# Four graph layers on one core: the row sums of the head attention inverted batch by batch, their spreading moved to DMAs, the projection's bias added by the matmul

## The chip, the cores and the metric

The program runs on one core of one Trainium2 chip. The metric is device time in microseconds (us). Three timed runs of the kernel before took 4028.14, 4030.9 and 4032.5 us; the median is 4030.9. The engines are TensorE (PE, with PEld for its weight loads), VectorE (DVE), ScalarE (ACT), GpSimd (POOL) and SyncE (SP), which only issues DMAs here. All synchronisation is by semaphores written out in the kernel.

## The reference, cut to what matters

Eight batches of 2048 nodes with 128 features pass through four graph layers, each as `x = x + layer(relu(layernorm(x)))`. The change touches the end of layer 1 (attention with four heads) and what prepares layer 2 (mean over neighbours):

```
out = einsum('bhnm,bhmd->bhnd', softmax(scores), v)      # layer 1, four heads of 32
x   = x + (out reshaped to [b, n, 128] @ W_o + b_o)
h   = relu(layernorm(x))                                 # layer 2
agg = (mask @ h) / deg
x   = x + relu(h @ W_self + b_self + agg @ W_neigh + b_neigh)
```

## The kernel before

Each stage of the program is one block in which every engine runs its own instruction list. Two stages matter.

**Head attention** (`head_attention`) loops over the eight batches. A batch has 128 steps `g`, eight chunks of 16; in a step PE forms the scores of 128 keys against 512 queries for two heads (`sc_ps`), then the scores whose maxima the chunk after next will need (`mx_ps`, two buffers), then the weighted sum of a step three earlier (`o_ps`). ACT takes the exponential, POOL multiplies it by the adjacency mask in three steps of four, DVE in the fourth (`g % 4 == 1`). DVE also reduces each `mx_ps` to maxima (`slot`). PE's pair of matmuls for one `mx_ps` waits until DVE is done with the pair two before (L1049). The sum over keys comes out of the same matmul as one more row, and SP stores the unnormalised rows to `heads_t` and the sums to `sums` in HBM (L1012, L1014), both per chunk.

**Output projection** (`nodes2`) first loads all sums of the eight batches (`all_sums`, 128x512), inverts them (L1352) and writes them back. Then it runs one turn per batch. `divide(b)`: PE spreads the four rows of reciprocals over 128 partitions by a matmul with a 0/1 matrix `sel`, in four quarters of 512 nodes (L1411, into `ry_ps`, two banks), and DVE multiplies `ot`, the unnormalised heads, by each quarter (L1320). `first(b)`: PE multiplies by `W_o` (L1419, into the same two banks), DVE adds `x1b`, that is x plus bias as POOL has formed it (L1303), into `x2` (L1329), takes statistics (L1333) and combines them; POOL forms the inverse root (L101) and DVE the shift (L94, `norm_shift`). ACT normalises to `hn` (L1377). `second(b)`: PE transposes `hn` (L1426), ACT keeps it (L1382), PE multiplies by both weights of layer 2 (L1439), ACT and DVE split the results into the half-precision `g` (L1392, L1348) and `own` (L1349). Each engine interleaves batches: DVE and PE do `divide(b+1)` and `first(b+1)` before `second(b)`, and DVE's shift stands between the two halves of `second(b)`.

There is one buffer each of `ot`, `rz`, `x1`, `x2`, `g` and `own`. The additions into `x2` of a batch wait until the batch before has been stored (`x2_stored`) and normalised (`normed`). SP issues the loads and stores in one written order; an issue that waits for a semaphore holds all that stand behind it.

Of the kernel before, what the change touches and what calls it, by code (L numbers as in the profile page):

```python
# [17 lines left out]
P = 128  # L18
# [886 lines left out]

def head_attention(nc, io, keep):
# [20 lines left out]
    with ExitStack() as stack:  # L927
# [19 lines left out]
        o_kept, o_stored = s.sem("o_kept"), [s.sem(f"o_stored{k}") for k in range(2)]  # L947
        block = s.block()
# [47 lines left out]
        def _(sp):  # L996
# [41 lines left out]
            sp.wait_ge(shift_placed, 32 * (CHUNKS * B + 1))  # L1038

# [69 lines left out]
        def _(dve):  # L1109
# [89 lines left out]
def nodes2(nc, io, keep):  # L1199
# [6 lines left out]
    with ExitStack() as stack:  # L1206
        s = Scope(nc, stack, "p2")
        ot = s.sb("ot", [P, N])
        all_sums = s.sb("all_sums", [P, BANK])
        rz = s.sb("rz", [HEADS, N])  # L1210
        sel = s.sb("sel", [HEADS, HEADS, HD])
        x1 = s.sb("x1", [P, T, F])
        x1b = s.sb("x1b", [P, T, F])
# [7 lines left out]
        bo, bs, bn = s.sb("bo", [P, F]), s.sb("bs", [P, F]), s.sb("bn", [P, F])  # L1221
        bias = s.sb("bias", [P, T, F])
# [6 lines left out]
        weights_in, consts_ready, sel_ready, bias_ready = (s.sem("weights_in"), s.sem("consts_ready"), s.sem("sel_ready"),  # L1229
                                                           s.sem("bias_ready"))  # L1230
        heads_loaded, x1_loaded = s.sem("heads_loaded"), s.sem("x1_loaded")
        spread, divided, y_done, x1b_done, x2_done = (s.sem("spread"), s.sem("divided"), s.sem("y_done"),
                                                               s.sem("x1b_done"), s.sem("x2_done"))
# [6 lines left out]
        PAIRS = T // 2  # L1240

        @block.sync
        def _(sp):
            sp.dma_start(wo[:], io["L1_gnn_W_o"][:]).then_inc(weights_in, 16)
            sp.dma_start(wns[:, 0:F], io["L2_gnn_W_neigh"][:]).then_inc(weights_in, 16)
            sp.dma_start(wns[:, F:2 * F], io["L2_gnn_W_self"][:]).then_inc(weights_in, 16)
            for buf, m in ((bo, "L1_gnn_b_o"), (bs, "L2_gnn_b_self"), (bn, "L2_gnn_b_neigh")):
                sp.dma_start(buf[:], io[m][0:1, :].partition_broadcast(P)).then_inc(weights_in, 16)

            def load(b):  # L1250
                sp.wait_ge(x1b_done, b)
                sp.dma_start(flat(x1[:]), node_tiles(io["x1"], b)).then_inc(x1_loaded, 16)
                sp.wait_ge(spread, CH * b)
                sp.dma_start(rz[:], io["sums"][bass.ds(b, 1)].rearrange("one p n -> p (one n)")).then_inc(heads_loaded, 16)
                sp.wait_ge(y_done, CH * b)
                sp.dma_start(ot[:], io["heads_t"][bass.ds(b, 1)].rearrange("one p n -> p (one n)")).then_inc(heads_loaded, 16)
# [12 lines left out]


            across = io["sums"].rearrange("b h (c n) -> (b h c) n", n=BANK)
            sp.dma_start(all_sums[:], across).then_inc(sums_loaded, 16)
            sp.wait_ge(rz_done, 1)
            sp.dma_start(across, all_sums[:]).then_inc(rz_stored, 16)
            sp.wait_ge(rz_stored, 16)
            load(0)
            load(1)
            store_x2(0)
# [4 lines left out]
            store_x2(B - 1)  # L1283
            store(B - 2)
            store(B - 1)
# [5 lines left out]
        def _(pool):  # L1291
            nc.gpsimd.memset(minus_half[:], -0.5).then_inc(consts_ready, 1)
            nc.gpsimd.memset(sel[:], 1.0).then_inc(sel_ready, 1)
            pool.wait_ge(sel_ready, 1)
            nc.gpsimd.affine_select(out=sel[:], in_=sel[:], compare_op=ALU.is_equal, fill=0.0, base=0,
                                    pattern=[[-1, HEADS], [0, HD]], channel_multiplier=1).then_inc(consts_ready, 1)
            pool.wait_ge(weights_in, 16 * 6)
            pool.wait_ge(consts_ready, 2)

            def first(b):  # L1300
                pool.wait_ge(x1_loaded, 16 * (b + 1))
                pool.wait_ge(x2_done, CH * b)
                nc.gpsimd.tensor_tensor(x1b[:], x1[:], bo[:].unsqueeze(1).to_broadcast([P, T, F]), ALU.add).then_inc(x1b_done, 1)  # L1303

            def root(b):
                norm_root(nc, pool, tmp, minus_half[:], rstd[:], chain, b * CHAIN + NORM_STEPS, rooted)

            first(0)
            root(0)
            with pool.Fori(0, B - 1) as b:  # L1310
                first(b + 1)
                root(b + 1)

        @block.vector
        def _(dve):
            def divide(b):
                dve.wait_ge(heads_loaded, 32 * (b + 1))
                for q in range(CH):
                    dve.wait_ge(spread, CH * b + q + 1)
                    nc.vector.tensor_tensor(ot[:, q * BANK:(q + 1) * BANK], ot[:, q * BANK:(q + 1) * BANK], ry_ps[:, q % 2, :],  # L1320
                                            ALU.mult).then_inc(divided, 1)

            def first(b):
                dve.wait_ge(x1b_done, b + 1)
                dve.wait_ge(x2_stored, 16 * b)
                dve.wait_ge(normed, b)
                for q in range(CH):
                    dve.wait_ge(y_done, CH * b + q + 1)
                    nc.vector.tensor_tensor(x2[:, 4 * q:4 * q + 4, :], ry_ps[:, q % 2, :].rearrange("p (t f) -> p t f", f=F),  # L1329
                                            x1b[:, 4 * q:4 * q + 4, :], ALU.add).then_inc(x2_done, 1)  # L1330
                    dve.wait_ge(x2_done, CH * b + q + 1)
                    for t in range(4 * q, 4 * q + 4):
                        last = nc.vector.bn_stats(st[:, t, :], x2[:, t, :])  # L1333
                last.then_inc(chain, 1)
# [15 lines left out]

            dve.wait_ge(sums_loaded, 16)
            nc.vector.reciprocal(all_sums[:], all_sums[:]).then_inc(rz_done, 1)  # L1352
            dve.wait_ge(weights_in, 16 * 6)
            for t in range(T):
                last = nc.vector.scalar_tensor_tensor(out=bias[:, t, :], in0=bn[:], scalar=keep["has_deg"][:, t:t + 1], in1=bs[:],
                                                      op0=ALU.mult, op1=ALU.add)
            last.then_inc(bias_ready, 1)
            dve.wait_ge(bias_ready, 1)
            divide(0)
            first(0)  # L1360
            shifts(0)
            with dve.Fori(0, B - 1) as b:
                divide(b + 1)
                first(b + 1)
                second(b, 0)
                shifts(b + 1)
                second(b, 1)
            second(B - 1, 0)
            second(B - 1, 1)

        @block.scalar
        def _(act):
            def first(b):
                act.wait_ge(chain, (b + 1) * CHAIN)
                act.wait_ge(turned, CH * b)
                for t in range(T):
                    last = nc.scalar.activation(hn[:, t, :], x2[:, t, :], ACT.Relu, bias=shift[:, t:t + 1], scale=rstd[:, t:t + 1])  # L1377
                last.then_inc(normed, 1)
# [14 lines left out]

            act.sem_inc(hT_kept, 2)
            first(0)
            with act.Fori(0, B - 1) as b:
                second(b)
                first(b + 1)
            second(B - 1)

        @block.tensor
        def _(pe):
            def divide(b):
                pe.wait_ge(heads_loaded, 32 * (b + 1))
                for q in range(CH):

                    if q < 2:
                        pe.wait_ge(x2_done, CH * b)
                    else:
                        pe.wait_ge(divided, CH * b + q - 1)  # L1410
                    nc.tensor.matmul(ry_ps[:, q % 2, :], sel[:].rearrange("k h d -> k (h d)"), rz[:, q * BANK:(q + 1) * BANK],  # L1411
                                     start=True, stop=True).then_inc(spread, 1)

            def first(b):
                for q in range(CH):
                    pe.wait_ge(divided, CH * b + min(q + 3, CH))
                    pe.wait_ge(x2_done, CH * b + max(q - 1, 0))
                    for t in range(4 * q, 4 * q + 4):
                        mm = nc.tensor.matmul(ry_ps[:, q % 2, (t % 4) * P:(t % 4 + 1) * P], ot[:, t * P:(t + 1) * P], wo[:],  # L1419
                                              start=True, stop=True)  # L1420
# [20 lines left out]

            pe.wait_ge(weights_in, 16 * 6)
            pe.wait_ge(consts_ready, 2)
            divide(0)
            first(0)
            with pe.Fori(0, B - 1) as b:
                divide(b + 1)
                first(b + 1)
# [276 lines left out]
```

## Time and profile before

| what | us |
| --- | --- |
| median of the timed runs | 4030.9 |
| the profiled execution's own time | 4027.71 |
| its span, first to last instruction | 4026.0 |
| busy: PE, DVE, POOL, ACT | 3508.9, 3219.3, 1943.1, 1722.5 |

The head attention lies between about 1034 and 2992 us of the span, the output projection between 3001.5 and 3233. A timeline row gives the start, the duration (of a merged group, first start to last end), engine, line, operation, result <- operands, the count, and in brackets how long the engine had been idle and what released it. A row with "SPq" is the issue of a DMA, not the transfer. PEclk is the granted clock as a share of 2.4 GHz, so 0.50 is 1.2 GHz.

### The profile page before, as it was taken

How to read it: one execution, taken by the hardware profiler on the slowest of the kernel's cores; microseconds unless marked ns; L12 is line 12 of the kernel's file. 1: busy time of each engine (PE TensorE's matmuls, PEld its weight loads, DVE VectorE, ACT ScalarE, POOL GpSimd, SP SyncE). 2: the span in 40 equal slices, each digit the busy share in tenths (PEclk: the TensorE clock that was granted, in tenths of full speed). 3: DMA queues.
4: the chain of work that ended last, by engine and by line, in shares of the span. 5: the costliest groups of instructions: out<-in, count | busy, mean ns of one | idle time of the engine just before them, and what ended most of it. 6: DMA issues, size and time to landing. Idle time of an engine off the chain costs nothing. (4 is left out here: it accounts for less than half of the span.)

```text
span 4026.0 us, 71217 instructions
## 1 busy us (share of the span) xinstructions
PE 3508.9 (87%) x20811; PEld 1822.6 (45%) x20811; DVE 3219.3 (80%) x7891; ACT 1722.5 (43%) x3431; POOL 1943.1 (48%) x868
## 2 busy tenths in 40 slices
PE   2226999965899999999999999999977889879999
PEld 2226999943111111111111111111115679779999
DVE  8996888855998998989989898998977745457777
ACT  5541111154465665656656565665643423310000
POOL 3440000010588888888888888888863201100000
PEclk6567999987799999999999999999987799989999
DMA  4322212147100000000001000000114544222211
GB/s 181 143 87 80 80 55 78 53 179 257 35 28 27 17 16 27 26 27 28 11 21 28 27 26 28 5 26 27 28 50 182 201 179 157 94 80 85 80 55 52
DMA packets 66863, 288.60 MB, mean 72 GB/s; under 512 B 12483, under 2 KB 14917, under 8 KB 47045
## 3 DMA queue, kind: packets, MB, share of 16 engines
q1 hardware_dynamic: 64228, 267.55, 19.0%
q0 software_dynamic: 2304, 16.84, 1.0%
q8 instruction: 183, 3.00, 0.3%
q14 instruction: 148, 1.20, 0.1%
HBM read 174.12 MB, written 110.23 MB: 71 GB/s over the span
## 5 line engine op out<-in xcount | busy, mean ns | idle before, releaser
L1194 POOL TENSOR_TENSOR a_w<-a_w,keep_mask_t 128x1024 f32<-128x1024 f32 x768 | 1687.4, 2222 | 361.7 <-ACT a_w L1181 361.7
L1130 DVE CUSTOM_DVE_ANT_0 a_mx_ps<-a_mx_ps,a_mbias 128x512 f32<-128x512 f32 x2112 | 1403.3, 718 | 222.0 <-PE a_mx_ps L1056 202.3
L1181 ACT ACTIVATE a_w<-a_sc_ps 128x512 f32<-128x512 f32 x2048 | 1111.6, 594 | 816.7 <-PE a_sc_ps L1093 815.3
L1072 PE MATMUL a_o_ps<-a_w,a_v 128*33 128x512 f32 x4096 | 1083.8, 609 | 4.7 <-POOL a_w L1194 4.7
L706 PE MATMUL g_acc<-g_hv,g_w 128*128 128x129 f32 x8192 | 924.4, 276 | 36.5 <-ACT g_hv L664 24.8
L706 PEld LDWEIGHTS g_acc<-g_hv,g_w 128*128 128x128 f32 x8192 | 922.9, 193 | 38.2 <-DVE g_w L643 38.2
L643 DVE SCALAR_TENSOR_TENSOR g_w<-g_row,keep_s,keep_mask_t 128x1024 f32<-128x1024 f32 x512 | 647.4, 1283 | 203.5 <-PE g_acc L706 184.0
L1093 PE MATMUL a_sc_ps<-a_qs,a_ks 97*128 97x512 f16 x2048 | 635.0, 392 | 25.0 <-issue 24.7
L1093 PEld LDWEIGHTS a_sc_ps<-a_qs,a_ks 97*128 97x128 f16 x2048 | 118.8, 97 | 845.0 <-ACT a_w L1181 798.0
L1056 PE MATMUL a_mx_ps<-a_ks,a_qs 32*128 32x512 f16 x2112 | 422.9, 397 | 51.3 <-DVE a_mx L1130 32.9
L1143 DVE TENSOR_TENSOR a_w<-a_w,keep_mask_t 128x1024 f32<-128x1024 f32 x256 | 351.3, 1372 | 0.0
L1056 PEld LDWEIGHTS a_mx_ps<-a_ks,a_qs 32*128 32x128 f16 x2112 | 99.6, 91 | 534.9 <-issue 412.1
L1130 DVE DVE_READ_ACCUMULATOR2_ANT a_mx<- 128x1 f32 x2112 | 294.7, 140 | 0.0
L1072 PEld LDWEIGHTS a_o_ps<-a_w,a_v 128*33 128x33 f32 x4096 | 151.4, 109 | 258.0 <-issue 189.0
L786 POOL MEMSET p_minus_half<- 128x16 f32 x1 | 0.1, 117 | 493.4 <-POOLq L531 493.4
L1624 PE MATMUL p_sum_ps<-p_g,keep_mask_t 128*128 (+1 forms) x2048 | 232.4, 275 | 2.8 <-DMA p_g<-g 2.8
L1624 PEld LDWEIGHTS p_sum_ps<-p_g,keep_mask_t 128*128 128x128 bf16 x2048 | 201.8, 99 | 27.2 <-DMA p_g<-g 2.9
L101 POOL TENSOR_TENSOR p_rstd<-p_tmp,p_minus_half 128x16 f32<-128x16 f32 x24 | 69.9, 2913 | 290.9 <-DVE p_tmp L88 290.9
L661 ACT COPY g_value<-keep_s 128x16 f32 (+1 forms) x16 | 3.3, 204 | 437.6 <-DMA g_h<-h_nodes 437.6
L396 PE MATMUL p_tp_ps<-keep_ident,p_hn 128*128 128x128 f32 x128 | 27.8, 363 | 175.6 <-DVE p_hn L276 175.6
L670 ACT ACTIVATE g_e<-g_y 128x1024 f32<-128x1024 f32 x16 | 16.9, 1058 | 327.7 <-DVE g_y L608 327.7
L1539 DVE SCALAR_TENSOR_TENSOR p_part<-p_sum_ps,keep_rdeg,p_own 128x128 f32<-128x128 f32 x128 | 44.6, 349 | 120.7 <-PE p_sum_ps L1624 120.7
(157 smaller groups left out, 2446.5 us busy)
## 6 DMA issues: line engine op xcount, KB each, us to landing
p_x<-x SPq DMA_DIRECT2D x24, 1024.0 KB, 8.2
g_h<-h_nodes SPq DMA_DIRECT2D x16, 1032.0 KB, 6.4
p_adj_in<-in_adj SPq DMA_DIRECT2D x16, 1024.0 KB, 6.8
g_row<-u_rows SPq DMA_DIRECT2D x32, 512.0 KB, 7.4
a_v<-v SPq DMA_DIRECT2D x18, 528.0 KB, 3.6
a_ks<-k_hi SPq DMA_DIRECT2D x72, 128.0 KB, 2.8
a_qs<-q_hi SPq DMA_DIRECT2D x72, 128.0 KB, 3.0
v<-p_v SPq DMA_DIRECT2D x8, 1056.0 KB, 6.9
```

Of the source, the lines that this page charges most:

```text
L101: nc.gpsimd.tensor_tensor(rstd, tmp[:, 3, :], minus_half, ALU.pow).then_inc(rooted, 1)
L643: nc.vector.scalar_tensor_tensor(out=w[:, g % PB, :], in0=row[:, k, cols], scalar=keep["s2_08"][:, bass.ds(b, 1), jt], in1=keep["mask_t"][ ...
L706: mm = nc.tensor.matmul(tile(half, it), w[:, g % PB, it * P:(it + 1) * P], hv[:, k, jt, :], start=(jt == 0 and it % 3 == 0), stop=(jt == T ...
L1056: mm = nc.tensor.matmul(mx_ps[:, buf, a, :], qs[u][a][hi, t * P:(t + 1) * P], ks[u][a][hi, kc * BANK:(kc + 1) * BANK], start=True, stop=True)
L1072: mm = nc.tensor.matmul(o_ps[2 * HD * a:2 * HD * a + HD + 1, c % 2, :], v[u][:, jt, a, :], w[:, g % PB, a, :], start=(jt == 0), stop=(jt = ...
L1093: nc.tensor.matmul(sc_ps[:, n % SB, :], ks[u][a][:, jt * P:(jt + 1) * P], qs[u][a][:, c * BANK:(c + 1) * BANK], start=True, stop=True).the ...
L1130: last = nc.vector.tensor_tensor_reduce(out=mx_ps[:, buf, a, :], in0=mx_ps[:, buf, a, :], in1=mbias[:, t, kc * BANK:(kc + 1) * BANK], scal ...
L1143: nc.vector.tensor_tensor(w[:, g % PB], w[:, g % PB], keep["mask_t"][:, jt, c * BANK:(c + 1) * BANK].unsqueeze(1).to_broadcast([P, 2, BANK ...
L1181: nc.scalar.activation(w[:, g % PB, a], sc_ps[:, n % SB], ACT.Exp, scale=SCALE).then_inc(exp_done, 1)
L1194: nc.gpsimd.tensor_tensor(w[:, g % PB], w[:, g % PB], keep["mask_t"][:, jt, c * BANK:(c + 1) * BANK].unsqueeze(1).to_broadcast([P, 2, BANK ...
L1539: nc.vector.scalar_tensor_tensor(out=part[:, t, :], in0=sum_ps[:, t % SLOTS, 0:F], scalar=keep["rdeg"][:, t:t + 1], in1=of(own, b)[:, 0, t ...
L1624: mm = nc.tensor.matmul(sum_ps[:, it % SLOTS, 0:2 * F], keep["mask_t"][:, jt, it * P:(it + 1) * P], of(g, b)[:, 0, jt, :], start=(jt == 0) ...
```

## The change

In the head attention, the sums of batch b-1 are loaded by SP at chunk 1 of batch b as a tile of 16x512, inverted by DVE at step 40 and written back by SP at chunk 4, under a branch that leaves out batch 0. The last batch's sums are done in the same way in the projection.

In the projection, SP loads the reciprocals spread: four loads per batch of one row each, broadcast over 32 partitions, into `rz`, now 128x2048. `divide` is a DVE product of two SBUF tiles; the spreading matmul and `sel` are gone. The bias `b_o` is split once by DVE into three bf16 parts, placed in the first three rows of `bo_rows` (the others are zero), and PE adds it by a matmul with a matrix of ones ahead of each quarter of y. POOL's addition is gone, and DVE adds `x1` itself. `ot`, `rz` and `x1` have two buffers, so loops run over pairs of batches. The order of SP and the start of the stage are rewritten.

```diff
@@ head_attention, SP, chunk c of batch b @@
+                    if c == 1:
+                        with sp.If(b > 0):
+                            for k in range(2):
+                                sp.wait_ge(o_stored[k], 64 * CH * b)
+                            sp.dma_start(sums[:], sums_of(io, before(nc, b))).then_inc(sums_loaded, 16)
+                    if c == CH:
+                        with sp.If(b > 0):
+                            sp.wait_ge(rz_done, b)
+                            sp.dma_start(sums_of(io, before(nc, b)), sums[:]).then_inc(rz_stored, 16)
@@ head_attention, DVE, step g of batch i @@
+                    if g == 2 * T + T // 2:
+                        with dve.If(i > 0):
+                            dve.wait_ge(sums_loaded, 16 * i)
+                            nc.vector.reciprocal(sums[:], sums[:]).then_inc(rz_done, 1)
@@ nodes2, SP @@
-            def load(b):
-                sp.wait_ge(x1b_done, b)
-                sp.dma_start(flat(x1[:]), node_tiles(io["x1"], b)).then_inc(x1_loaded, 16)
-                sp.wait_ge(spread, CH * b)
-                sp.dma_start(rz[:], io["sums"][bass.ds(b, 1)]...).then_inc(heads_loaded, 16)
-                sp.wait_ge(y_done, CH * b)
-                sp.dma_start(ot[:], io["heads_t"][bass.ds(b, 1)]...).then_inc(heads_loaded, 16)
+            def load(b, k):
+                for h in range(HEADS):
+                    sp.dma_start(rz[k][h * HD:(h + 1) * HD, :],
+                                 io["sums"][bass.ds(b, 1), h, :].partition_broadcast(HD)).then_inc(heads_loaded[k], 16)
+                sp.dma_start(ot[k][:], io["heads_t"][bass.ds(b, 1)]...).then_inc(heads_loaded[k], 16)
+                sp.dma_start(flat(x1[k][:]), node_tiles(io["x1"], b)).then_inc(x1_loaded[k], 16)
...
-            with sp.Fori(0, B - 2) as b:
-                load(b + 2)
-                store_x2(b + 1)
-                store(b)
+            def turn(b, k):
+                store_x2(b)
+                load(b + 2, k)
+                store(b)
+            load(0, 0)
+            sp.dma_start(sums[:], sums_of(io, B - 1)).then_inc(sums_loaded, 16)
...
+            load(1, 1)
             sp.wait_ge(rz_done, 1)
+            sp.dma_start(sums_of(io, B - 1), sums[:]).then_inc(rz_stored, 16)
             sp.wait_ge(rz_stored, 16)
+            with sp.Fori(0, B // 2 - 1) as i:
+                turn(2 * i, 0)
+                turn(2 * i + 1, 1)
@@ nodes2, POOL @@
-                nc.gpsimd.tensor_tensor(x1b[:], x1[:], bo[:].unsqueeze(1).to_broadcast([P, T, F]), ALU.add).then_inc(x1b_done, 1)
@@ nodes2, DVE @@
-                    nc.vector.tensor_tensor(ot[:, q * BANK:(q + 1) * BANK], ot[...], ry_ps[:, q % 2, :], ALU.mult)
+                    nc.vector.tensor_tensor(ot[k][:, q * BANK:(q + 1) * BANK], ot[k][...], rz[k][...], ALU.mult)
+            divide(0, 0, 0)
+            dve.wait_ge(weights_in, 16 * 6)
+            split_bo()
+            first(0, 0, 0)
+            shifts(0)
...
+            nc.vector.reciprocal(sums[:], sums[:]).then_inc(rz_done, 1)
+            batches(dve, turn)
@@ nodes2, PE @@
-                    nc.tensor.matmul(ry_ps[:, q % 2, :], sel[:]..., rz[:, q * BANK:(q + 1) * BANK], start=True, stop=True)
+                    nc.tensor.matmul(ry_ps[:, q % 2, :], ones[:], bo_rows[:]..., start=True, stop=False, skip_group_check=True)
                     for t in range(4 * q, 4 * q + 4):
-                        mm = nc.tensor.matmul(ry_ps[...], ot[:, t * P:(t + 1) * P], wo[:], start=True, stop=True)
+                        mm = nc.tensor.matmul(ry_ps[...], ot[k][:, t * P:(t + 1) * P], wo[:], start=False, stop=True,
+                                              skip_group_check=True)
```

SP's list in the projection's loop, kernel before: `x<-p_x` is the store of x2, and `p_x<-x` the load of x1.

```order
L1252 DMA p_x<-x 128x2048
L1253 REGISTER_ALU
L1254 ISA
L1254 DMA p_rz<-sums 4x2048
L1256 DMA p_ot<-heads_t 128x2048
L1260 ISA
L1260 DMA x<-p_x 128x2048
L1263 REGISTER_ALU
L1265 ISA
L1265 DMA g<-p_g 128x4096
L1268 ISA
L1268 DMA own<-p_own 128x2048
```

The same list in the changed kernel, from the stores of one batch on:

```order
L1298 ISA
L1298 DMA g<-p_g 128x4096
L1301 DMA own<-p_own 128x2048
L1292 REGISTER_ALU
L1293 ISA
L1293 DMA x<-p_x 128x2048
L1286 ISA
L1286 DMA p_rz<-sums 32x2048
```

Before, the store of x2 of batch b+1 stands ahead of the stores of g and own of batch b; now it stands behind them, and the loads of two batches on follow it.

DVE's list in the head attention of the changed kernel, around step 40; `a_mx` and `a_mx_ps` belong to the maxima of one step:

```order
L1152 ISA a_mx_ps,a_mx<-a_mx_ps,a_mbias 128x512
L1152 ISA a_mx 128x1
L1181 COMPARE_AND_BRANCH
L1182 REGISTER_ALU
L1183 RECIPROCAL a_sums<-a_sums 16x512
L1181 UNCONDITIONAL_BRANCH
L1147 REGISTER_ALU
L1152 ISA a_mx_ps,a_mx<-a_mx_ps,a_mbias 128x512
```

The four rows from the comparison to the unconditional branch are new; before, the maxima of step 40 follow those of step 39 directly.

## Rows read from the trace of the kernel before

**Rows 1.** Stretches: length, busy PE, PEld, DVE, ACT, POOL, PE clock, DMA share, GB/s.
```profile
1034.00:2992.00 1958.00, 1925.17 (x8262) 372.82 (x8264) 1733.54 (x4503) 1177.74 (x2174) 1687.36 (x768) 0.98 0.08 22
3069.97:3093.73 23.76, 20.37 (x88) 15.06 (x88) 19.25 (x49) 11.49 (x29) 7.39 (x2) 0.79 0.59 222
3188.77:3209.80 21.03, 18.78 (x84) 14.73 (x84) 15.50 (x48) 9.82 (x25) 2.91 (x1) 0.78 0.36 150
3209.80:3227.10 17.30, 10.63 (x48) 8.87 (x48) 6.05 (x16) 10.69 (x26) 0.00 (x0) 0.80 0.29 121
```

**Rows 2.** Timeline, POOL's addition and DVE's shift, in one turn and in the sixth.
```profile
3086.61 4.51 POOL L1303 TENSOR_TENSOR p_x1b<-p_x,p_bo 128x2048 f32<-128x2048 f32 x1
3086.70 4.45 DVE L94 SCALAR_TENSOR_TENSOR p_shift<-p_tmp,p_rstd 128x16 f32<-128x16 f32 x1
...
3205.82 0.17 DVE L94 SCALAR_TENSOR_TENSOR p_shift<-p_tmp,p_rstd 128x16 f32<-128x16 f32 x1
```

**Rows 3.** Timeline of SP's issues, x2's store, g's store, x1's load.
```profile
3082.10 0.36 SPq L1260 DMA_DIRECT2D x<-p_x  x1
...
3093.64 0.35 SPq L1265 DMA_DIRECT2D g<-p_g  x1
...
3095.16 0.44 SPq L1252 DMA_DIRECT2D p_x<-x  x1
```

**Rows 4.** DMA issues of one turn: size, then us from issue to landing.
```profile
g<-p_g SPq DMA_DIRECT2D x1, 1024.0 KB, 3.9
own<-p_own SPq DMA_DIRECT2D x1, 1024.0 KB, 6.7
p_x<-x SPq DMA_DIRECT2D x1, 1024.0 KB, 8.2
```

**Rows 5.** Timeline, sixth turn and tail: PE's first transposes, ACT's normalisation.
```profile
3199.08 0.91 PEld L1426 LDWEIGHTS p_tp_ps<-keep_ident,p_hn 128*128 128x128 f32 x8
...
3208.90 6.26 ACT L1377 ACTIVATE p_hn<-p_x,p_shift,p_rstd 128x128 f32<-128x128 f32 x16
...
3215.22 1.97 PE L1426 MATMUL p_tp_ps<-keep_ident,p_hn 128*128 128x128 f32 x8 [6.62 <-ACT p_hn L1377]
```

**Rows 6.** Timeline, y of one turn and its first addition; the stretch's clock (0.50).
```profile
3074.41 5.83 PE L1419 MATMUL p_ry_ps<-p_wo,p_ot 128*128 128x128 f32 x32
...
3076.62 0.69 DVE L1329 TENSOR_TENSOR p_x<-p_ry_ps,p_x1b 128x512 f32<-128x512 f32 x1 [1.42 <-PE p_ry_ps L1419]
...
3076.37:3077.17 0.80, 0.80 (x6) 0.80 (x6) 0.55 (x1) 0.00 (x0) 0.00 (x0) 0.50 0.94 379
```

**Rows 7.** Timeline, head attention around step 40: DVE, then PE, then POOL.
```profile
2827.86 0.70 DVE L1130 CUSTOM_DVE_ANT_0 a_mx_ps<-a_mx_ps,a_mbias 128x512 f32<-128x512 f32 x1
...
2829.13 0.14 DVE L1130 DVE_READ_ACCUMULATOR2_ANT a_mx<- 128x1 f32 x1
...
2830.97 1.54 DVE L1143 TENSOR_TENSOR a_w<-a_w,keep_mask_t 128x1024 f32<-128x1024 f32 x1
...
2827.32 0.39 PE L1056 MATMUL a_mx_ps<-a_ks,a_qs 32*128 32x512 f16 x2
...
2831.01 0.39 PE L1056 MATMUL a_mx_ps<-a_ks,a_qs 32*128 32x512 f16 x2
...
2832.05 6.62 POOL L1194 TENSOR_TENSOR a_w<-a_w,keep_mask_t 128x1024 f32<-128x1024 f32 x3 [0.63 <-ACT a_w L1181]
```

**Rows 8.** The reciprocal; a branch on DVE in another stage (ns, least/median/most).
```profile
3008.51 3.35 DVE L1352 RECIPROCAL p_all_sums<-p_all_sums 128x512 f32<-128x512 f32 x1 [18.03 <-DMA p_all_sums<-sums]
...
L651 DVEq COMPARE_BRANCH  x16: 43/50/63, 355.2 to 3918.8; - x16
```

**Rows 9.** Start of the projection, first issue, bias sums; DMAs of 1008 to 1017.
```profile
3001.53 0.37 SPq L1244 DMA_DIRECT2D p_wo<-in_L_gnn_W_o  x1
...
3011.78 4.19 DVE L1355 SCALAR_TENSOR_TENSOR p_bias<-p_bn,keep_has_deg,p_bs 128x128 f32<-128x128 f32 x16
...
DMA packets 790, 2.35 MB, mean 261 GB/s; under 512 B 221, under 2 KB 221, under 8 KB 790
```

More of the change, by code:

```diff
@@ L903, in _, with sums_of, before @@
                 batch(b)
+def sums_of(io, b):
+    return io["sums"][bass.ds(b, 1)].rearrange("one h (c n) -> (one h c) n", n=BANK)
+def before(nc, b):
+    return nc.s_assert_within(b - 1, 0, B - 1, skip_runtime_bounds_check_because="only where b > 0")
 def head_attention(nc, io, keep):
@@ L947, in head_attention @@
         o_kept, o_stored = s.sem("o_kept"), [s.sem(f"o_stored{k}") for k in range(2)]
+        sums = s.sb("sums", [HEADS * CH, BANK])
+        sums_loaded, rz_done, rz_stored = s.sem("sums_loaded"), s.sem("rz_done"), s.sem("rz_stored")
         block = s.block()
@@ L1207, in nodes2 @@
         s = Scope(nc, stack, "p2")
[L1208 to L1213, printed above, removed]
+        ot = [s.sb(f"ot{k}", [P, N]) for k in range(2)]
+        rz = [s.sb(f"rz{k}", [P, N]) for k in range(2)]
+        x1 = [s.sb(f"x1{k}", [P, T, F]) for k in range(2)]
+        sums = s.sb("sums", [HEADS * CH, BANK])
         x2 = s.sb("x2", [P, T, F])
@@ L1221, in nodes2 @@
         bo, bs, bn = s.sb("bo", [P, F]), s.sb("bs", [P, F]), s.sb("bn", [P, F])
+        bo_part = [s.sb(f"bo_part{k}", [P, F], BF16) for k in range(3)]
+        bo_left = s.sb("bo_left", [P, F])
+        bo_rows = s.sb("bo_rows", [P, 4, F], BF16)
+        ones = s.sb("ones", [P, P], BF16)
         bias = s.sb("bias", [P, T, F])
@@ L1349, in second @@
                     nc.vector.tensor_tensor(own[:, tiles, :], g_ps[:, q % GB, :, F:2 * F], bias[:, tiles, :], ALU.add).then_inc(own_done, 1)
-            dve.wait_ge(sums_loaded, 16)
[L1352 to L1369, printed above, removed]
+            def split_bo():
+                nc.vector.tensor_copy(bo_part[0][:], bo[:]).then_inc(bo_done, 1)
+                dve.wait_ge(bo_done, 1)
+                nc.vector.tensor_tensor(bo_left[:], bo[:], bo_part[0][:], ALU.subtract).then_inc(bo_done, 1)
+                dve.wait_ge(bo_done, 2)
+                nc.vector.tensor_copy(bo_part[1][:], bo_left[:]).then_inc(bo_done, 1)
+                dve.wait_ge(bo_done, 3)
+                nc.vector.tensor_tensor(bo_part[2][:], bo_left[:], bo_part[1][:], ALU.subtract).then_inc(bo_done, 1)
+                nc.vector.tensor_scalar(bo_part[0][:], bo_part[0][:], keep["ident"][:, 0:1], None, ALU.mult).then_inc(bo_done, 1)
+                dve.wait_ge(bo_done, 5)
+                for k in (1, 2):
+                    nc.vector.scalar_tensor_tensor(out=bo_part[0][:], in0=bo_part[k][:], scalar=keep["ident"][:, k:k + 1], in1=bo_part[0][:],
+                                                   op0=ALU.mult, op1=ALU.add).then_inc(bo_done, 1)
+                    dve.wait_ge(bo_done, 5 + k)
+                nc.vector.tensor_copy(bo_rows[:], bo_part[0][:].unsqueeze(1).to_broadcast([P, 4, F])).then_inc(bo_done, 1)
@@ new lines, in turn @@
+            def turn(b, k, half):
+                if not last(b):
+                    divide(b + 1, 1 - k, half + k)
+                    first(b + 1, 1 - k, half + k)
+                second(b, 0)
+                if not last(b):
+                    shifts(b + 1)
+                second(b, 1)
+            divide(0, 0, 0)
[3 more added lines that the diff above has]
+            shifts(0)
+            for t in range(T):
+                ins = nc.vector.scalar_tensor_tensor(out=bias[:, t, :], in0=bn[:], scalar=keep["has_deg"][:, t:t + 1], in1=bs[:],
+                                                     op0=ALU.mult, op1=ALU.add)
@@ L1371, in _ @@
+            ins.then_inc(bias_ready, 1)
+            dve.wait_ge(bias_ready, 1)
+            dve.wait_ge(sums_loaded, 16)
+            nc.vector.reciprocal(sums[:], sums[:]).then_inc(rz_done, 1)
+            batches(dve, turn)
         @block.scalar
@@ L1376, in first @@
                 for t in range(T):
-                    last = nc.scalar.activation(hn[:, t, :], x2[:, t, :], ACT.Relu, bias=shift[:, t:t + 1], scale=rstd[:, t:t + 1])
-                last.then_inc(normed, 1)
+                    ins = nc.scalar.activation(hn[:, t, :], x2[:, t, :], ACT.Relu, bias=shift[:, t:t + 1], scale=rstd[:, t:t + 1])
+                ins.then_inc(normed, 1)
             def keep_hT(b, q):
@@ L1392, in second, with turn, first @@
                         nc.scalar.copy(g[:, 2 * r:2 * r + 2, 0, :], g_ps[:, r % GB, :, 0:F]).then_inc(hi_done, 1)
+            def turn(b, k, half):
+                second(b)
+                if not last(b):
+                    first(b + 1)
             act.sem_inc(hT_kept, 2)
             first(0)
[L1396 to L1399, printed above, removed]
+            batches(act, turn)
         @block.tensor
         def _(pe):
-            def divide(b):
-                pe.wait_ge(heads_loaded, 32 * (b + 1))
+            def first(b, k):
                 for q in range(CH):
[L1407 to L1416, printed above, removed]
+                    pe.wait_ge(divided, CH * b + q + 1)
                     pe.wait_ge(x2_done, CH * b + max(q - 1, 0))
+                    nc.tensor.matmul(ry_ps[:, q % 2, :], ones[:], bo_rows[:].rearrange("p t f -> p (t f)"), start=True, stop=False,
+                                     skip_group_check=True)
                     for t in range(4 * q, 4 * q + 4):
-                        mm = nc.tensor.matmul(ry_ps[:, q % 2, (t % 4) * P:(t % 4 + 1) * P], ot[:, t * P:(t + 1) * P], wo[:],
-                                              start=True, stop=True)
+                        mm = nc.tensor.matmul(ry_ps[:, q % 2, (t % 4) * P:(t % 4 + 1) * P], ot[k][:, t * P:(t + 1) * P], wo[:],
+                                              start=False, stop=True, skip_group_check=True)
                     mm.then_inc(y_done, 1)
@@ L1440, in second, with turn @@
                         mm.then_inc(g_done, 1)
+            def turn(b, k, half):
+                if not last(b):
+                    first(b + 1, 1 - k)
+                second(b)
             pe.wait_ge(weights_in, 16 * 6)
             pe.wait_ge(consts_ready, 2)
[L1444 to L1448, printed above, removed]
-                second(b)
-            second(B - 1)
+            pe.wait_ge(bo_done, 8)
+            first(0, 0)
+            batches(pe, turn)
 def neighbours(nc, io, keep):
```

80 lines of the change are left out of this document (35 added, 45 removed).

## Prediction

> **What bounds the kernel now.** I read the stretches by stage first. The head attention, from 1034 to 2992 us, holds TensorE (PE) busy for 1925 of 1958 us at clock 0.98, so whatever holds PE there is paid in full [rows 1]. The output projection comes after it: from its second turn on five turns take 23.76 us each, the sixth 21.03, the tail 17.30 [rows 1]. No engine fills a turn there; it is a ring of waits. The timeline shows why five turns are longer than the sixth: VectorE's (DVE) shift, 0.17 us when alone, takes 4.45 us from 3086.70 while GpSimd (POOL) adds the bias to x1 for 4.51 us from 3086.61 [rows 2]. Then I read SyncE's issues, since the change reorders them: x2 is stored at 3082.10, 11.5 us ahead of g at 3093.64 [rows 3], and landing times [rows 4].
>
> The Trainium skill (SBUF — State Buffer, SBUF: two separate sides) says that a GpSimd operation and a VectorE operation with two SBUF inputs, or in a mode that takes both ports, exclude each other for a whole instruction; the shift has two SBUF inputs, so the trace agrees.
>
> **Part 1: seven reciprocals in the head attention.** One takes 3.35 us, set by its 512 columns [rows 8]; sixteen partitions take no less. It stands at step 40 of 128, once in each of seven batches. The branch around it costs 50 ns [rows 8], and its two small DMAs per batch are issued by SyncE, which PE does not wait for at that point; I take both as nothing. In the trace the reduction of step 40 begins at 2827.86 and is read out by 2829.27; with the reciprocal ahead it begins at 2831.1 and ends at 2832.6. PE has two buffers of maxima, so its pair for step 42, now at 2831.01, must wait for that: 1.6 us [rows 7]. Then DVE's mask of step 41 (1.54 us at 2830.97) slides to 2833.8, into the POOL operation begun at 2832.05 (6.62 us for three, 2.2 each), so to 2834.2; the reduction of step 42 ends near 2836.9, and PE's pair for step 44, due at 2836.3 with its pace of 1.84 us per step ((2831.01 - 2827.32)/2), loses 0.6 more [rows 7]. That is 2.2 us each, 15 us for seven. Bounds: nothing (added DVE work cannot speed PE) to 3.35 plus one POOL operation of 2.2, 5.5 each, 39 us. I take 2.2, which is worked out from the nearest rows.
>
> **Part 2: one turn of the projection.** Removed: the spreading matmuls with the waits between them, the POOL addition (4.51) and with it 4.3 us of the shift. Added: a divide from SBUF, in the 0.69 us that such quarters take now [rows 6], and four bias matmuls of 512 columns. The trace has none with bf16; two half-precision ones of 512 columns take 0.39 us at full clock [rows 7], so 0.2 each, 0.4 at clock 0.50; zero and 0.8 are the ends. All that would shorten the turn. But SyncE now issues g and own of batch b-1, then x2 of batch b, then the six loads of b+2. The x2 store has been ready since before the g store was; it stands behind the wait for g. And DVE may not write x2 for the next batch before that store has landed. So a third megabyte in line now gates the turn.
>
> Count from the start of the divide (t = 0, as at 3093.73). Today's third transfer in line, the x1 load, is issued at 3095.16 and lands 8.2 us later, at t = 9.6; g alone takes 3.9 [rows 3, 4]. I put x2's landing at 9.6. The other gate, ScalarE's (ACT) normalisation of the batch before, which must have read x2, ends at 3208.90 + 6.26, t = 5.4 [rows 5], and the first two quarters of y are ready by then; so x2 comes last. From there: add of a quarter 0.7 with its hand-over, t = 10.3, which frees the bank for PE's third quarter. PE has stood idle for some six us and is at clock 0.50: a quarter took 3074.41 to 3076.62, 2.2 us [rows 6], plus 0.4 bias, t = 12.9; the fourth, already in flow, 2.0, t = 14.9. Then the second part: in the sixth turn from PE's first transpose (its weights, 3199.08) to the turn's end at 3209.80, 10.7 us; in the tail, cold, from 3215.22 to 3227.10, 11.9 [rows 1, 5]. I take 11.0: t = 25.9. Bounds of this turn: 24.9 (fourth quarter and second part at full clock) to 27.2 (cold all through). Six turns: 6 x 25.9 = 155.4 against 5 x 23.76 + 21.03 = 139.8, so +15.6 us, 9 to 23. The other loads do not gate: rz as 32-partition transfers at 261 GB/s is 4.0 us [rows 9], ot and x1 2.9 each ((9.7 - 3.9)/2, g's issue to the third landing, less g, over two), so all is in by 9.6 + 9.8 = 19.4, before the next divide.
>
> The Trainium skill (DMA: Bandwidth & Descriptors, Queues, rings and completion order) says that each DMA engine consumes the descriptors of one issuing queue in ring order, which bears the place in line out. By its per-transfer fit (Anatomy of one DMA) an estimate for three megabytes is 9.2 us, which would take 3 us off the six turns.
>
> **Part 3: the start of the stage.** Today 3001.53 (first issue) to 3069.97 (second turn), 68.4 us [rows 1, 9]. After, from the first issue: rz and ot in by about 9 (2.5 for issue and latency, 4.0, 2.9), x1 and weights by 14.5, nine small operations that split the bias 2.5, t = 17; first quarters and statistics 11, t = 28 (PE cold); root 2.9 (POOL's one operation in the sixth turn, rows 1), sixteen bias sums 4.2 [rows 9], reciprocal 3.35, t = 39; SyncE writes the sums back and waits, 2.5; the x2 store behind that lands 3.9 later, t = 45.5; from landing to the turn's end 25.9 - 9.6 = 16.3, t = 62. That is 6 us less; 0 to 10 are the ends. The tail is as now.
>
> **Sum.** +15 - 6 + 15.6 = +25 us on the profiled execution's 4027.7, so 4053. The timed runs' median, 4030.9, lies 3.2 higher, so **4056**. The own range of this case is 4041 to 4070 (head attention 11 to 18, start -10 to 0, turns 9 to 23; the high ends are not all met at once). Under 0.2% (8 us) no change can be told.
>
> **Rivals.**
> 1. The x2 store does not gate: it lands before ACT is done, at t = 5.4. For it: one megabyte alone takes 3.9 [rows 4]. Against: two others are queued ahead. The turn is then 5.4 + 0.7 + 2.6 + 2.0 + 10.9 = 21.6, six of them 10 us less than now: 15 - 6 - 10 = -1, 4030; if in addition rival 2 holds, 4016. The total passes from slower to not slower where x2 lands at t = 5.5 or sooner. Chance 0.15.
> 2. The reciprocals hide in DVE's idle time (DVE is busy 1734 of 1958 us there [rows 1]) and cost 2 us in all: 4043. Against: the idle time comes in pieces, and PE runs only two buffers ahead. Chance 0.15.
> 3. The reciprocal shuts POOL out as the shift is shut out today, so that it waits for POOL and POOL for it: 5.5 each, 38 in all, 4080. For it: rows 2; against: one SBUF input, and 6.5 ns a column is no fast mode. Chance 0.10. By the page on SBUF named above a one-input operation outside the two-port modes takes no lock, which speaks against this rival.
> That the loads are double-buffered changes nothing by itself in the loop: they land early either way.
>
> **How the numbers follow.** My case has 0.60. Rival 1 is split: 0.09 faster by more than 8 us (with a cheap head attention), 0.06 within. Rival 2 with a turn at its low bound gives 0.05 more within 0.2%. Faster 0.09, same 0.11, slower 0.80. The range leaves out rival 1's fast part and most of rival 3: 4028 to 4077.
>
> **What would show it.** In the changed profile SyncE's x2 store should come a microsecond behind own, DVE's first addition of a turn should start near t = 10 after waiting for that store, PE should be at clock 0.50 there, a turn should last 25 to 27 us, the shift 0.2 us. In the head attention PE should miss about two us behind each reciprocal, and the stretch should be some 15 us longer. If turns last under 22 us, or the head attention grows by less than 5 us, I was wrong.

## The result, and the profile after

The changed kernel takes 4041.8 us (median of 7 runs, 4037.1 to 4044.7) against 4028.0 before (7 runs): a ratio of 1.0034, 95% interval 1.0023 to 1.0044. It is slower by some 14 us, where 25 were forecast. The profiled execution has a span of 4040.1 us, 14.1 more than before.

The stretches by stage, with the columns of [rows 1]; the last two rows are pieces of the turns above them, from DVE's first addition on:

```profile
1034.00:3000.00 1966.00, 1920.90 (x8262) 372.30 (x8260) 1751.98 (x4504) 1178.20 (x2175) 1682.65 (x768) 0.98 0.08 22
3069.98:3096.01 26.03, 16.03 (x83) 14.28 (x84) 15.45 (x48) 11.45 (x30) 2.90 (x1) 0.80 0.71 242
3096.01:3121.12 25.11, 15.00 (x83) 13.24 (x84) 15.46 (x49) 11.39 (x30) 2.90 (x1) 0.86 0.73 251
3198.29:3222.70 24.41, 15.64 (x83) 13.89 (x84) 15.34 (x48) 11.26 (x29) 2.90 (x1) 0.86 0.31 129
3222.70:3240.57 17.87, 11.26 (x48) 9.33 (x48) 6.04 (x17) 10.90 (x27) 0.00 (x0) 0.81 0.42 176
...
3079.98:3086.00 6.02, 5.18 (x23) 4.96 (x24) 5.28 (x16) 0.00 (x0) 0.00 (x0) 0.50 1.00 261
3106.00:3112.00 6.00, 4.83 (x27) 4.38 (x27) 5.76 (x19) 0.76 (x2) 0.00 (x0) 0.66 1.00 259
```

A turn has less work for PE, DVE and POOL than in [rows 1] (PE 15 to 16 us busy, 20.4 before; DVE 15.5, 19.3 before; POOL 2.9, 7.4 before), the same for ACT, and is longer. The six turns take 26.03, 25.11, 26.01, 25.15, 26.01 and 24.41 us, 152.7 in all, against 139.8.

SyncE's stores of one turn, the counterpart of [rows 3], and when they land, the counterpart of [rows 4] (last number: us from issue to landing):

```profile
3069.89 0.36 SPq L1298 DMA_DIRECT2D g<-p_g  x1
3070.34 0.38 SPq L1301 DMA_DIRECT2D own<-p_own  x1
3070.97 0.72 SPq L1293 DMA_DIRECT2D x<-p_x  x1
```

```profile
g<-p_g SPq DMA_DIRECT2D x1, 1024.0 KB, 3.9
own<-p_own SPq DMA_DIRECT2D x1, 1024.0 KB, 5.9
x<-p_x SPq DMA_DIRECT2D x1, 1024.0 KB, 8.9
```

x2 is issued 1.0 us after the divide's start and lands 8.9 us later, at t = 9.9. DVE's timeline in that turn (divide, first addition, shift):

```profile
3069.98 2.49 DVE L1347 TENSOR_TENSOR p_ot<-p_ot,p_rz 128x512 f32<-128x512 f32 x4
3079.98 0.69 DVE L1356 TENSOR_TENSOR p_x<-p_ry_ps,p_x 128x512 f32<-128x512 f32 x1 [7.52 <-DMA x<-p_x]
...
3092.12 0.17 DVE L94 SCALAR_TENSOR_TENSOR p_shift<-p_tmp,p_rstd 128x16 f32<-128x16 f32 x1
```

The first addition waits 7.52 us for that landing. The shift takes 0.17 us, where [rows 2] had 4.45: POOL has nothing beside it now.

Head attention around the last of the seven reciprocals, the counterpart of [rows 7] (timeline of DVE, then PE, then POOL):

```profile
2832.78 3.33 DVE L1183 RECIPROCAL a_sums<-a_sums 16x512 f32<-16x512 f32 x1
...
2838.58 1.73 DVE L1165 TENSOR_TENSOR a_w<-a_w,keep_mask_t 128x1024 f32<-128x1024 f32 x1
...
2837.47 0.39 PE L1078 MATMUL a_mx_ps<-a_ks,a_qs 32*128 32x512 f16 x2 [1.34 <-DVE a_mx L1152]
...
2841.68 0.39 PE L1078 MATMUL a_mx_ps<-a_ks,a_qs 32*128 32x512 f16 x2 [0.47 <-DVE a_mx L1152]
...
2837.10 2.13 POOL L1220 TENSOR_TENSOR a_w<-a_w,keep_mask_t 128x1024 f32<-128x1024 f32 x1 [0.62 <-ACT a_w L1207]
```

PE stalls twice. At its pace of 1.84 us per step the first pair comes 1.41 us late and the second 0.53, the latter after a mask that POOL had lengthened. All seven batches show the same two stalls to 0.02 us: 13.6 us in all. Yet the stretch from the first score matmul to the last weighing grew by only 9.0 (1952.8 to 1961.9). Most of the rest came back at the batches' starts, where PE has been idle for over 3 us and runs at its lower clock for a while: the first seven steps of batches 1 to 7 take 3.7 us more in sum than at 1.84 us per step, 7.8 in the kernel before. The weighing of one step there (four matmuls), before and then after:

```profile
1537.18 1.92 PE L1072 MATMUL a_o_ps<-a_w,a_v 128*33 128x512 f32 x4
...
1540.28 1.05 PE L1072 MATMUL a_o_ps<-a_w,a_v 128*33 128x512 f32 x4
```

```profile
1534.43 1.92 PE L1094 MATMUL a_o_ps<-a_w,a_v 128*33 128x512 f32 x4
...
1537.04 1.05 PE L1094 MATMUL a_o_ps<-a_w,a_v 128*33 128x512 f32 x4
```

Before, the second step of these weighings (1537.18) is still at the lower clock; after, it is already at the higher one.

The start of the projection, the counterpart of [rows 9] (first issue, first divide, last reciprocal, x2's first store, first addition of the second batch):

```profile
3009.49 1.72 SPq L1286 DMA_DIRECT2D p_rz<-sums  x4
...
3018.69 2.50 DVE L1347 TENSOR_TENSOR p_ot<-p_ot,p_rz 128x512 f32<-128x512 f32 x4 [21.20 <-DMA p_ot<-heads_t]
...
3044.54 3.34 DVE L1416 RECIPROCAL p_sums<-p_sums 16x512 f32<-16x512 f32 x1
...
3049.84 0.35 SPq L1293 DMA_DIRECT2D x<-p_x  x1
...
3054.95 0.69 DVE L1356 TENSOR_TENSOR p_x<-p_ry_ps,p_x 128x512 f32<-128x512 f32 x1 [4.73 <-DMA x<-p_x]
```

From 3009.49 to the second turn at 3069.98 it takes 60.5 us, 7.9 less than before.

### The profile page after: what moved, and what is told of

It is laid out like the page before. It is cut to its first block and busy times, and to the rows that moved or that the text cites. A ratio compares the mean times of both kernels' runs of the same rounds, so it can differ in the third digit from the quotient of the medians.

```text
span 4040.1 us, 71163 instructions
## 1 busy us (share of the span) xinstructions
PE 3464.4 (86%) x20771; PEld 1811.5 (45%) x20779; DVE 3215.6 (80%) x7906; ACT 1722.9 (43%) x3431; POOL 1902.6 (47%) x859
```

## The experiments

All times are medians with the ratio to the kernel before, timed beside each (its medians there: 4027.7 for experiments 1 to 4, 4028.9 for 6, 7, 10 and the changed kernel of 9, 4027.0 for 5, 8 and the kernel before of 9). Cuts in the code are marked by three dots.

**1. The store of x2 ahead of g and own.**

```diff
             def turn(b, k):
-                store_x2(b)
-                load(b + 2, k)
-                store(b)
+                store_x2(b + 1)
+                store(b)
+                load(b + 3, k)
...
```

The issues ahead of the loop and behind it are rewritten to fit. The loads keep their place behind the stores of g and own; x2's store alone moves.

> The changed kernel with one edit: SyncE issues x2 of batch b+1 ahead of g and own of batch b, and the loads of b+3 behind them. Theory (x2, third in line, gates the turn): the wait for the x2 store in front of DVE's first addition goes, the addition then waits for ACT's normalisation, some 5.4 us after the divide's start instead of 10.0, and a turn falls from 25.4 us to 20.7 to 21.6; six turns give back 23 to 28 us of the changed kernel's 4041.8, so 4014 to 4019. Rival (the turn is bound by what the DMA engines move, six megabytes a turn at a share of 0.65 now): the store lands earlier but loads or stores behind it take its place, the turn stays above 24 us, at most 9 us come back, 4033 or more.

4015.8 us, 0.9968 (0.9956 to 0.9980). A turn and its first addition:

```profile
3096.83:3117.62 20.79, 15.02 (x83) 13.28 (x84) 15.46 (x49) 11.39 (x30) 2.90 (x1) 0.92 0.89 303
```

```profile
3102.48 0.69 DVE L1360 TENSOR_TENSOR p_x<-p_ry_ps,p_x 128x512 f32<-128x512 f32 x1 [3.17 <-ACT p_hn L1429]
```

As the theory said: the addition starts at t = 5.65 and waits for ACT, the turn's clock is 0.92 (0.80 to 0.86 in the changed kernel), and 26 us come back. The DMA engines are busy for 0.89 of the turn, and turns take 20.4 to 20.9 us, so the rival's bound of 24 us does not show.

**2. Seven reciprocals left out.**

```diff
-                            nc.vector.reciprocal(sums[:], sums[:]).then_inc(rz_done, 1)
+                            dve.sem_inc(rz_done, 1)
```

> The changed kernel without the seven reciprocals in the head attention (branch, waits and the two small DMAs per batch stay; the sums of seven batches are left uninverted). Theory A (a reciprocal holds PE for 1.95 us, 1.42 at the second step behind it and 0.53 two steps on; the changed kernel's head attention grew by 8.0 and not 13.7 only because its clock came back sooner at the batches' starts, 3.6 us, and the stage began 2.0 us sooner, neither of which the reciprocals do): both stalls go, 4028 with the early clock, up to 4032 without. Theory B (the reciprocals cost 1.1 us each net, since a batch that is longer by them meets the clock better): 4033 to 4036, the clock at the batches' starts as late as in the kernel before.

4028.6 us, 1.0003 (0.9995 to 1.0012): both stalls are gone and 13 us with them. PE's pairs of steps 42 and 44 in the last batch come at its pace, without a wait:

```profile
2831.83 0.39 PE L1078 MATMUL a_mx_ps<-a_ks,a_qs 32*128 32x512 f16 x2
...
2835.51 0.39 PE L1078 MATMUL a_mx_ps<-a_ks,a_qs 32*128 32x512 f16 x2
```

The total is theory A's. The profile is less plain: its head attention takes 1954.9 us, only 7 less than in the changed kernel's first profile, and its batches' starts are late by 7.8 us in sum, as in the kernel before, which was theory B's sign. The rest of the 13 lies where the edit changes nothing, 4.6 in the last stage (786.6 us, against 791.2) and 2.6 in the projection. So this experiment shows whose the stalls are, but not what a reciprocal costs net; that is read from several profiles below.

**3. Two reciprocals in place of one.**

```diff
...
+                            nc.vector.reciprocal(spare[:], sums[:])
                             nc.vector.reciprocal(sums[:], sums[:]).then_inc(rz_done, 1)
```

> The changed kernel with two reciprocals of 512 columns in place of each one in the head attention (the second result is not used). Theory A (PE runs two buffers of maxima ahead, and one reciprocal already uses them up): the second costs its whole 3.3 us, PE stalls 4.7 us at the second step behind and 0.5 two steps on, seven cost 23 us more than in the changed kernel, 4065. Theory B (cost grows with DVE's time at the net rate of 1.1 us per reciprocal): 8 us more, 4050.

4076.1 us, 1.0114 (1.0099 to 1.0128): 34 us more, not 23. DVE and PE around one pair:

```profile
2867.02 3.33 DVE L1184 RECIPROCAL a_spare<-a_sums 16x512 f32<-16x512 f32 x1
2870.29 3.28 DVE L1185 RECIPROCAL a_sums<-a_sums 16x512 f32<-16x512 f32 x1
...
2874.92 0.60 PE L1079 MATMUL a_mx_ps<-a_ks,a_qs 32*128 32x512 f16 x2 [4.56 <-DVE a_mx L1153]
```

The second does cost its whole length, so theory B falls. What A missed is the clock: idle for 4.56 us, PE resumes at the lower one (granted clock 0.50; the pair takes 0.60, 0.39 in the single case). The step is 5.72 us late and those behind it 0.4 to 1.9 more.

**4 and 5. The reciprocal in four pieces, and in two.**

```diff
+        RZ_STEPS = [36, 40, 44, 48]
...
-                    if g == 2 * T + T // 2:
+                    if g in RZ_STEPS:
...
                         with dve.If(i > 0):
                             dve.wait_ge(sums_loaded, 16 * i)
-                            nc.vector.reciprocal(sums[:], sums[:]).then_inc(rz_done, 1)
+                            nc.vector.reciprocal(sums[:, cols], sums[:, cols]).then_inc(rz_done, 1)
```

In two: RZ_STEPS = [40, 48], and 256 columns in cols in place of 128.

> The changed kernel with each reciprocal of 512 columns cut into four of 128 columns, at steps 36, 40, 44 and 48 of the batch. Theory A (what costs is the one long hold; 0.84 us is less than PE's two buffers of maxima cover, and DVE makes it up in its idle time until the next piece): no stall of PE behind a piece, the changed kernel's time less 13.7, 4028 (up to 4032 if the clock at the batches' starts comes late). Theory B (what costs is DVE's time, 3.35 us per batch in any cut): 4040 to 4042, as the changed kernel.

> The changed kernel with each reciprocal cut into two of 256 columns, at steps 40 and 48. Theory (PE's lead of two buffers covers a hold of 3.34 - 1.41 = 1.9 us, and a half takes 1.7): no stall of PE, the time of four quarters, 4031. Rival (the cover is only what DVE's idle pieces of 0.4 us give): 0.5 to 1.2 us at each half, 7 to 17 us in all, 4038 to 4048.

Four pieces: 4031.4 us, 1.0008 (0.9999 to 1.0017), and PE waits for no maximum behind any of them; theory A holds. All 28 pieces (duration in ns, least, median and most):

```profile
L1185 DVE RECIPROCAL a_sums<-a_sums x28: 934/935/942, 1349.8 to 2840.3; 16x128 f32<-16x128 f32 x28
```

They use 3.74 us of DVE per batch where one took 3.33, so it is the length of the hold that costs, not DVE's time. Two pieces: 4034.9 us, 1.0019 (1.0010 to 1.0029), between the two forecasts. The piece at step 40 costs PE nothing, the one at step 48 does, in each batch:

```profile
2843.68 2.06 DVE L1166 TENSOR_TENSOR a_w<-a_w,keep_mask_t 128x1024 f32<-128x1024 f32 x1
...
2848.57 1.74 DVE L1185 RECIPROCAL a_sums<-a_sums 16x256 f32<-16x256 f32 x1
...
2851.66 0.39 PE L1079 MATMUL a_mx_ps<-a_ks,a_qs 32*128 32x512 f16 x2 [0.51 <-DVE a_mx L1153]
```

DVE comes to step 48 already behind, from a mask that took 2.06 us (1.22 when alone) beside POOL's, so PE's lead is partly spent. It loses 0.59 and 0.32 us, 6.4 in seven batches. The cover is a property of the place, not a constant.

**6. An addition put back on POOL.**

```diff
...
+                pool.wait_ge(bias_ready, 1)
+                pool.wait_ge(spare_done, b)
+                nc.gpsimd.tensor_tensor(spare[:], bias[:], bo[:].unsqueeze(1).to_broadcast([P, T, F]), ALU.add).then_inc(spare_done, 1)
```

> The changed kernel with an addition on GpSimd of the size of the one that the change removed (16x128 columns, 4.5 us, its result unused), begun behind GpSimd's root of each batch, where the removed one began. Theory (two instructions that exclude each other: the removal freed DVE's shift): the shift takes 4.4 us again, a turn grows from 25.4 to 29.7, seven shifts 28 to 30 us in all, 4070. Rival (the shift was long for its own reasons or the time hides, as SyncE's stores are the bound of a turn): the turn stays under 26.5, 4042 to 4048.

4049.0 us, 1.0047 (1.0032 to 1.0063): 7 us more than the changed kernel, not 28. POOL's addition and the four quarters of DVE's divide in the second batch, then POOL's addition and DVE's shift in one turn:

```profile
3045.87 8.82 POOL L1343 TENSOR_TENSOR p_spare<-p_bias,p_bo 128x2048 f32<-128x2048 f32 x1 [4.49 <-DVE p_bias L1416]
3049.09 6.74 DVE L1352 TENSOR_TENSOR p_ot<-p_ot,p_rz 128x512 f32<-128x512 f32 x4
...
3094.09 4.51 POOL L1343 TENSOR_TENSOR p_spare<-p_bias,p_bo 128x2048 f32<-128x2048 f32 x1
...
3095.11 3.52 DVE L94 SCALAR_TENSOR_TENSOR p_shift<-p_tmp,p_rstd 128x16 f32<-128x16 f32 x1
```

The same divide in the changed kernel:

```profile
3047.81 2.41 DVE L1347 TENSOR_TENSOR p_ot<-p_ot,p_rz 128x512 f32<-128x512 f32 x4
```

The exclusion is there: the shift ends as POOL's addition does (3098.6). But a turn grows by under 2 us only (27.4 in the mean of five, 25.7 without). POOL starts 1.0 us ahead of the shift, and while DVE is held, PE and ACT prepare its next operands: the last four pairs of g and own then take 2.7 us, where without the hold they take 3.7, waiting for ACT. The removal of POOL's addition is thus worth some 2 us a turn here, not 4.3.

**7. The kernel before with the changed order of stores alone.**

```diff
                 load(b + 2)
-                store_x2(b + 1)
                 store(b)
+                store_x2(b + 1)
```

> The kernel before with one part of the change alone: SyncE issues x2 of batch b+1 behind g and own of batch b instead of ahead of them. Theory (the place in line decides): the store lands some 9.6 us after the divide's start, DVE's first addition of a turn moves from 6.6 to 10 and waits for that store, PE is colder behind it; a turn grows from 23.8 to 27 to 28, six turns 20 to 25 us, 4048 to 4053. Rival (what made the turn long in the changed kernel is the six loads in front of the next stores, not the order of the three stores): under 4034.

4045.6 us, 1.0040 (1.0024 to 1.0055). Its first addition of a turn that begins at 3097.73, and that turn:

```profile
3107.49 0.69 DVE L1329 TENSOR_TENSOR p_x<-p_ry_ps,p_x1b 128x512 f32<-128x512 f32 x1 [5.41 <-DMA x<-p_x]
```

```profile
3097.73:3124.65 26.92, 21.73 (x88) 16.68 (x88) 18.09 (x48) 11.54 (x29) 7.41 (x2) 0.75 0.51 196
```

The addition moves to t = 9.76 and a turn from 23.76 to 26.9 us. The turn and the total lie just under the forecast's low ends (27 and 4048). The order alone costs 17 us, more than the whole change.

**8. x2 held back, but first of the three.** The kernel of experiment 1 with this edit:

```diff
             def store_x2(b):
-                sp.wait_ge(x2_done, CH * (b + 1))
+                if isinstance(b, int) and b == 0:
+                    sp.wait_ge(x2_done, CH)
+                else:
+                    sp.wait_ge(own_done, PAIRS * b)
```

> The kernel with x2 stored ahead of g and own, but the x2 store is held back until g and own of the batch before are computed, so that the three are issued within a microsecond or two as in the changed kernel, x2 first in place of third. Theory (place in line: a transfer issued first has the DMA engines to itself): x2 lands 4 to 5 us after the divide's start, ahead of ACT's normalisation, DVE's first addition starts near 5.7 and a turn stays at 20.6 us, 4016. Rival (the transfers share the engines, so three issued together all land near 9.6): the addition waits for the x2 store until 9 to 10, turns of 25 us, 4040.

4016.0 us, 0.9968 (0.9956 to 0.9979). Landings in the turn from 3093.59, which lasts 20.86 us:

```profile
x<-p_x SPq DMA_DIRECT2D x1, 1024.0 KB, 3.9
g<-p_g SPq DMA_DIRECT2D x1, 1024.0 KB, 5.8
own<-p_own SPq DMA_DIRECT2D x1, 1024.0 KB, 8.9
```

Issued within 1.1 us, first to third land at 3.9, 5.8 and 8.9, whichever tensor it is. So the place in line decides, not the issue time.

**9. Both kernels once more.**

> The changed kernel once more, unedited, to tell what belongs to the change from what differs between two executions. Expected from the structure: PE's two stalls behind each reciprocal (1.41 and 0.53 us late, seven times, 13.6 us) and the turns (25.1 to 26.0) come again to a tenth; chance in one execution: the loads in front of the head attention, the return of PE's clock at the batches' starts (0.2 to 0.4 us late in the first profile, 0.1 to 1.6 in the kernel before) and the last stage, which together made the first profile some 5 us shorter than its stalls and turns say. Time 4037 to 4045. If instead the clock comes back early again in all seven batches, the early return belongs to the change.

> The kernel before once more, unedited, for one look: the head attention from its first score matmul to its last mask should again take 1953 us (1952.8 in the first profile, against 1962 to 1967 in four profiles with whole reciprocals), turns of 23.8 us, and the last stage between 787 and 794 us, which differs from one execution to the next in both kernels.

The changed kernel: 4041.9 us, 1.0035 (1.0024 to 1.0047), its profile 4040.2; the two stalls and the turns come again to 0.1 us. Head attention, first score to last weighing: 1966.1 now, 1961.9 at first. The batches' starts are late by 6.9 us in sum, 3.7 at first, so much of the early return of the clock in the first profile was chance. The kernel before: 4026.2 in its one run, head attention 1952.6. What differs between executions of one kernel is the clock's return at the batches' starts and the last stage (787.5 us here, 791.2 at first).

**10. Both edits together.** Experiments 1 and 4 in one kernel.

> The changed kernel with both edits, x2 stored ahead of g and own, and each reciprocal cut into four of 128 columns. If the two are independent (one gave 26 us back in the projection, the other 10.5 in the head attention), 4041.8 - 26 - 10.5 = 4005. Rival (the clock of the one stage or the loads of the other are tied together): over 4012.

4002.0 us, 0.9931 (0.9918 to 0.9945), 3 us under the sum of the two: neither takes from the other, and this beats both kernels, the one before by 27 us.

## Why the prediction was right in its causes and wrong in its size

The mechanisms were those forecast, on both sides of the sum: x2's store third in line and gating each turn (experiments 1, 7 and 8), the reciprocal overrunning PE's lead (2 to 5). The step that failed is the sizing, above all that of part 1: "whatever holds PE there is paid in full". PE's stalls measured 13.6 us (15 forecast) and were not paid in full: the head attention grew by 9.0 us in the first profile and by 10.7 over several, both below its own range of 11 to 18.

| term, us | predicted | first profile | several profiles |
|---|---|---|---|
| PE's stalls behind seven reciprocals | +15 | +13.6 | +13.6 |
| head attention, net | +15 | +9.0 | +10.7 |
| start of the projection | -6 | -7.9 | -7.9 |
| six turns | +15.6 | +12.9 | +12.7 |
| behind the sixth turn | 0 | +2.4 | +0.8 |
| whole projection | +9.6 | +7.3 | +5.6 |

The net of the head attention over several profiles is the mean of five with whole reciprocals (1964.2) less that of six without a stall (1953.5). The projection runs from its first issue to the next stage's first: 232.2 in two profiles of the kernel before, 237.9 in six with its changed form (236.8 to 239.4). Its pieces in the last column run between SyncE's issues of g.

- **Part 1, the term that is furthest off.** The stalls were right in place, number and nearly in size (1.41 and 0.53 us late, 1.6 and 0.6 forecast; the branch and the two DMAs cost nothing that shows). What I left out is that PE is not at one clock through a batch. The first seven steps of batches 1 to 7 run late by 3.7 to 6.9 us in sum in the five profiles with whole reciprocals and by 7.0 to 8.7 in the six without a stall. So some 2.7 of the 13.6 come back. What sets the moment at which the clock returns stays open: with two pieces, where a batch is longer by 0.9 us, nothing came back (10.3 us late).
- **Part 2.** In the turn from 3069.98 my steps can be laid on the trace: landing 9.9 (9.6 forecast), third quarter done at 13.1 (12.9), fourth at 15.3 (14.9), turn 26.03 (25.9). But I priced all six as cold. In the second and fourth PE's clock came back while y was computed (0.66 and 0.64 over six us from the addition's start, against 0.50 in the others of the five) and they took 25.1; in the sixth no loads follow x2's store, which lands 7.7 us after its issue in place of 8.9, and it took 24.4. That is the 2.7 us.
- By the fit of the Trainium skill that the prediction names (DMA: Bandwidth & Descriptors, Anatomy of one DMA), which that section gives for DMAs issued by GpSimd, three megabytes take an estimated 9.2 us. Here, issued by SyncE, the third landed 10.0 us after the first's issue; the measurement decides.
- **Part 3.** x2's landing was forecast for 45.5 after the first issue and the addition behind it starts at 45.5. That it fits so well is luck: the store was issued at 40.4 (41.6 forecast) and took 5.0 (3.9). From there to the turn's end it took 15.0 us, not 16.3 less a hand-over: the cold price again (the clock was 0.72 over six us from that addition, not 0.50).
- **Rival 1** was wrong for this kernel, and with the store first in line nearly right in its turn, 20.4 to 20.9 us (21.6 forecast), but not in its total (4030; experiment 1 took 4015.8). **Rival 2** falls with the 13.6 us of stalls, which go with the reciprocals (experiments 2 and 4). **Rival 3** falls with the two stalls, 1.95 us together and not 5.5; the reciprocal itself took 3.33 us in all seven batches.

The prediction's sum was 24.6 us and the two first profiles differ by 14.1. Of the 10.5 between them, 6.0 are the head attention, 1.9 the start and 2.7 the turns; the end of the projection gave 2.4 the other way, and the last 2.3 lie outside both stages (the head attention began 2.0 us sooner, the last stage was 1.2 shorter, the way between the two stages 1.0 longer). The forecast also added 3.2 us, by which the median of three runs lay above the profiled execution. Over seven runs that is 0.3, and nothing for the changed kernel, whose profiled execution took 4041.8 like its median.

Over several profiles the parts give 10.7 + 5.6 = 16.3 us, against 13.8 and 13.1 between medians, with an interval of 9 to 19. That remainder is no larger than what single executions of one kernel differ by; its cause stays open.

What remains is why a change that removes some 4 us of work from every turn made it longer. Whole projection, us, one profile each:

| | x2's store ahead of g | x2's store behind own |
|---|---|---|
| spreading by matmul, bias on POOL | 232.0 (before) | 251.1 (experiment 7) |
| spreading by DMA, bias by matmul | 208.3 (experiment 1) | 239.4 (the change) |

The new computation gains 24 us where x2 goes first and 12 where it goes last. The place of x2's store costs 19 us with the old computation and 31 with the new, and takes the whole gain.

## What to carry to other kernels

Where one queue carries several stores, put the one that gates the next turn in front, even if it was ready long before: the third of three megabytes lands 5 us after the first, and that was worth more than the computation saved (31 us against 24). A long instruction on a helper engine costs what it exceeds the lead of the engine that waits; cut it below that lead, and look at the place, since the lead may be spent there already. Price stretches behind a pause of TensorE at both clocks, and carry both ends.

## What the runs showed of the hardware

- A reciprocal of 16 partitions takes 3.33 us for 512 columns, 1.74 for 256 and 0.94 for 128: 6.2 ns a column and about 0.14 us of fixed cost.
- With operands in SBUF the divide is exposed to POOL too: in experiment 6 its four quarters took 6.74 us beside POOL's addition (which took 8.82 there, 4.5 in a later turn), 2.41 in the changed kernel without it. By the rule of the Trainium skill (SBUF — State Buffer, SBUF: two separate sides) a VectorE operation with two SBUF inputs and a GpSimd operation that reads SBUF exclude each other; the trace agrees.
- An idle time of 1.3 us left PE's next matmul pair at 0.39 us, one of 4.6 us (experiment 3) at 0.60 and a granted clock of 0.50, the lower of its two.
